# A selective-scan layer in which a quarter of the state readout moves from GpSimd to TensorE, and state sums become transposes

## The chip, the cores and the metric

The kernel runs on one core of a Trainium2 chip, in one launch. The metric is the device time in microseconds (us), the median of several runs. A profiled execution gives the trace from which all rows come.

## The reference

32 sequences of 256 tokens with 128 channels pass through four layers with a residual: linear attention, a gated feed-forward layer, a Mamba layer, and the feed-forward layer again. Only the Mamba layer is changed:

```python
dA = exp(delta[..., None] * A)                       # per channel d (256) and state n (16)
s = dA_t * s + dx_t[:, :, None] * B_t[:, None, :]    # scan over 256 tokens
y = einsum('bdn,bn->bd', s, B_t) + Dp * x_t          # readout
y = y * silu(z);  return y @ W_out
```

B appears twice: it drives the states, and it reads them out. delta, B, z and x come from matrix products, a convolution of four taps and a softplus.

## The kernel before, in words

A **unit** is two sequences, 512 columns; there are 16 units. In the Mamba layer (`mamba_layer`) channels lie on the 128 partitions in two halves (h), and time runs along the columns. The 16 states of each of the two halves are taken two at a time: **pair** k = 0 to 15 of a unit, 1024 columns in `states`, with eight such slots in rotation. Each pair goes through five steps, on four engines:

- ScalarE: `exps` (line 1149), two exponentials into `decay`, which lies in PSUM and has room for two pairs.
- **Drive**, dx times B: by GpSimd for pairs 0, 4, 7, 8 and 15 (line 864), by VectorE from a PSUM copy of dx for the eleven others (line 913).
- **Scan**: VectorE, one instruction of 1024 columns (line 923), in place in `states`.
- **Readout**: GpSimd multiplies the scanned pair by B again (line 870), in place.
- **Sum**: TensorE adds the two states into `ps_y` by products with the identity (`reduce`; all its products are recorded at line 970). After a half's eight pairs, VectorE multiplies `ps_y` by the gate (`take_y`, line 931).

Each engine runs a list of its own, written out by hand and in order, with semaphores between them. Everything else of the neighbouring units is hung on a **slot** k of that list. On VectorE: at slot k it drives pair k+2 and scans pair k; `take_y` of half 1 of the unit before at slot 3 and of half 0 at slot 11; `take_delta` (line 905) at 7 and 9; `add_out` (line 936) at 10. On ScalarE: at slot k the exponentials of pair k+1; then `silu` with two table loads (lines 1106 to 1117) at 2, `take_b` (1123) at 4, `copy_dx` (1140) at 5 and 14, `softplus_dt` (1130 to 1135) at 6 and 8, the normalisation (158) at 9, `copy_xt` (1096) at 11, `copy_z` (1102) at 12 and 13. On TensorE: at slot k the sum of pair k-2, and the products of the units ahead. On GpSimd: at slot k the drive of pair k+4 if it is one of its five, and the readout of pair k; `take_dx` (857) at 10. The SP queue copies B of each unit to DRAM and back, spread over all partitions, in four transfers of 1 MB (`spread_b`, line 838). Units 0, 1, 14 and 15 are written out; the twelve between are a loop with a body of four units.

A semaphore lets ScalarE write the exponentials of pair k only when the scan of pair k-2 has ended:

```python
after(act, scanned, u * NI + k - ND + 1)     # exps, ND = 2 pairs
dve.wait_ge(decay_ready, u * NI + k + 1)     # scan
dve.wait_ge(reduced, u * NI + (h + 1) * NJ)  # take_y
```

## Time and profile before

| | |
|---|---|
| median of 3 runs | 1312.22 us (1309.91 to 1312.49) |
| profiled execution, its own time | 1311.65 us |
| its span in the trace | 1309.9 us |
| instructions | 14848 |
| granted TensorE clock, mean | 0.955 |

In the tables of stages each row is a stretch: its length, then the busy time and count of instructions of TensorE's matmuls (PE), its weight loads (PEld), VectorE (DVE), ScalarE (ACT) and GpSimd (POOL), the granted TensorE clock as a share of 2.4 GHz, and the load on the DMA engines. In a timeline a row is one or more equal instructions in sequence: start, duration, engine, line, tiles; in brackets the idle time before it and what ended it. Matmul ends are modelled, so for TensorE distances from start to start say more than durations. Each float32 product appears as two matmul records, a transpose as one.

### The profile page before, as it was taken

What the parts mean: (1) busy time and instruction counts of PE and PEld (TensorE: products, weight loads), DVE (VectorE), ACT (ScalarE), POOL (GpSimd) and SP (SyncE); (2) the same over time, 40 slices, a digit from 0 to 9 for tenths busy, and PEclk for the clock granted to TensorE, in tenths of its full rate; (3) what the DMA queues carried; (4) which work ended last, traced back from release to release, by engine and by line L of the source; (5) the groups of instructions that cost most, each with busy time, mean ns of one, the idle gap of its engine ahead of it and who ended that gap; (6) DMA issues with size and microseconds to landing.
All of it is one profiled execution on the core that took longest, in us unless ns stands there. A gap on an engine that the chain in (4) does not pass through costs nothing. (4 is left out here: it accounts for less than half of the span.)

```text
span 1309.9 us, 14848 instructions
## 1 busy us (share of the span) xinstructions
PE 1121.7 (86%) x3680; PEld 592.4 (45%) x3680; DVE 1178.5 (90%) x1467; ACT 772.7 (59%) x1365; POOL 1151.3 (88%) x819
## 2 busy tenths in 40 slices
PE   5899999779688898988889889888888988987688
PEld 3676666657233343343333334334333333432366
DVE  4999999879289999999999999999999999899788
ACT  3544444377575756757566575765756657554295
POOL 5888878688189999999999999999999999999796
PEclk9999999979889998989989999998998999989989
DMA  5000000000040303113031130311303113030002
GB/s 179 1 1 0 0 0 0 1 1 2 33 188 39 129 0 130 77 54 130 1 129 77 54 129 0 129 69 62 130 0 129 74 56 129 1 129 0 1 33 97
DMA packets 14816, 78.37 MB, mean 60 GB/s; under 512 B 2848, under 2 KB 3616, under 8 KB 6432
## 3 DMA queue, kind: packets, MB, share of 16 engines
q1 hardware_dynamic: 14752, 77.70, 14.9%
q14 instruction: 47, 0.39, 0.1%
q8 instruction: 17, 0.28, 0.1%
HBM read 72.98 MB, written 4.72 MB: 59 GB/s over the span
## 5 line engine op out<-in xcount | busy, mean ns | idle before, releaser
L870 POOL TENSOR_TENSOR mamba_states<-mamba_states,mamba_b_all 128x1024 f32<-128x1024 f32 x256 | 597.9, 2362 | 31.8 <-DVE mamba_states L923 31.8
L923 DVE TENSOR_TENSOR_SCAN mamba_states<-mamba_decay,mamba_states 128x1024 f32<-128x1024 f32 x256 | 577.2, 2275 | 17.9 <-ACT mamba_decay L1149 17.9
L970 PE MATMUL mamba_ps_y<-mamba_states,ident 128*128 128x512 f32 x1024 | 498.6, 617 | 40.4 <-POOL mamba_states L870 40.3
L1149 ACT ACTIVATE mamba_decay<-mamba_delta,mamba_a_neg 128x510 f32<-128x510 f32 x512 | 331.1, 680 | 201.8 <-DVE mamba_states L923 199.4
L970 PEld LDWEIGHTS mamba_ps_y<-mamba_states,ident 128*128 128x128 f32 x1024 | 193.4, 196 | 304.9 <-issue 213.5
L913 DVE TENSOR_TENSOR mamba_states<-mamba_ps_dx,mamba_b_all 128x1024 f32<-128x1024 f32 x176 | 211.8, 1204 | 11.3 <-ACT mamba_ps_dx L1140 10.9
L864 POOL TENSOR_TENSOR mamba_states<-mamba_dx,mamba_b_all 128x1024 f32<-128x1024 f32 x80 | 188.9, 2361 | 0.2
L625 PE MATMUL att_ps_sum<-att_kv,att_triangle 128*128 128x288 f32 x512 | 142.5, 411 | 18.1 <-POOL att_kv L495 17.3
L495 POOL TENSOR_TENSOR att_kv<-att_qk,att_v_one 128x1152 f32<-128x1152 f32 x64 | 137.8, 2174 | 8.9 <-DVE att_qk L538 7.6
L625 PEld LDWEIGHTS att_ps_sum<-att_kv,att_triangle 128*128 128x128 f32 x512 | 91.6, 191 | 49.7 <-POOL att_kv L495 21.7
L970 PE MATMUL mamba_ps_y<-mamba_xc,mamba_d_diag 128*128 128x512 f32 x64 | 45.4, 798 | 70.4 <-DVE mamba_y_gated L931 70.4
L556 DVE TENSOR_REDUCE att_num_den<-att_prod 128x144 f32<-128x1152 f32 x64 | 91.0, 1422 | 12.4 <-ACT att_prod L719 11.2
L547 DVE TENSOR_TENSOR att_prod<-att_ps_sum,att_qk 128x576 f32<-128x576 f32 x128 | 94.3, 737 | 5.7 <-PE att_ps_sum L625 5.6
L377 ACT ACTIVATE ffn_xn<-x_res,ffn_shift,ffn_rstd 128x128 f32<-128x128 f32 x128 | 52.7, 483 | 29.9 <-POOL ffn_shift L247 29.9
L970 PE MATMUL mamba_bank_b<-mamba_xt,mamba_w_tap 128*128 128x512 f32 x128 | 59.8, 591 | 0.0
L970 PE MATMUL mamba_ps_t<-mamba_xt,mamba_w_tap 128*128 128x512 f32 x128 | 57.9, 594 | 0.0
L857 POOL TENSOR_TENSOR mamba_dx<-mamba_delta,mamba_xc 128x1024 f32<-128x1024 f32 x16 | 37.6, 2348 | 21.9 <-DVE mamba_delta L905 21.9
L158 ACT ACTIVATE att_xn<-x_res,att_shift,att_rstd 128x128 f32 (+1 forms) x64 | 26.3, 482 | 49.7 <-POOL att_shift L149 49.7
L510 POOL TENSOR_TENSOR att_att<-att_num_den,att_inv_den 128x256 f32<-128x256 f32 x32 | 20.2, 632 | 40.0 <-DVE att_inv_den L562 40.0
L970 PEld LDWEIGHTS mamba_ps_y<-mamba_xc,mamba_d_diag 128*128 128x128 f32 x64 | 11.6, 226 | 96.6 <-DVE mamba_y_gated L931 96.1
L613 PE MATMUL att_ps_qkv<-w_qkv,att_xt 128*128 128x384 f32 x128 | 49.4, 511 | 3.1 <-DVE att_qk L538 2.4
L1096 ACT COPY mamba_xt<-mamba_ps_t 128x512 f32<-128x512 f32 x16 | 9.4, 587 | 69.5 <-PE mamba_ps_t L167 69.5
(125 smaller groups left out, 1536.3 us busy)
## 6 DMA issues: line engine op xcount, KB each, us to landing
mamba_b_all<-b_rows SPq DMA_DIRECT2D x64, 1024.0 KB, 7.6
out_x<-x_res SPq DMA_DIRECT2D x16, 256.0 KB, 2.0
x_res<-in_x SPq DMA_DIRECT2D x1, 3584.0 KB, 13.2
x_res<-in_x SPq DMA_DIRECT2D x1, 512.0 KB, 3.6
conv_w<-in_conv_w SPq DMA_DIRECT2D x1, 512.0 KB, 4.7
b_rows<-mamba_b_t SPq DMA_DIRECT2D x16, 32.0 KB, 1.6
w_in<-in_W_in SPq DMA_DIRECT2D x1, 256.0 KB, 10.3
w_dt<-in_W_dt SPq DMA_DIRECT2D x1, 256.0 KB, 10.1
```

Of the source, the lines that this page charges most:

```text
L377: op = nc.scalar.activation(xn[:, u % 2, j * P:(j + 1) * P], unit(u, j * P, (j + 1) * P), ACT.Identity, bias=shift[:, u % NR, j:j + 1], sc ...
L495: nc.gpsimd.tensor_tensor(kv[:, s, t], k.broadcast_to([P, H, HE, HD]), v.broadcast_to([P, H, HE, HD]), ALU.mult).then_inc(kv_ready, 1)
L547: nc.vector.tensor_tensor(out, sums, q.unsqueeze(3).broadcast_to([P, NBK, HB, HE, HD]), ALU.mult).then_inc(prod_ready, 1)
L556: nc.vector.tensor_reduce(num_den[:, t], prod[:, t, :, :, 0:HD + t], AX_X, ALU.add).then_inc(reduced, 1)
L613: op = nc.tensor.matmul(ps_qkv[:, t, 0:3 * D], xt[:, par, j * P:(j + 1) * P], w_qkv[:], start=True, stop=True)
L625: op = nc.tensor.matmul(ps_sum[:, n % 2, b, 0:BC], triangle[:], kv[:, s, t, h:h + HB].rearrange("p h e d -> p (h e d)"), start=True, stop= ...
L864: nc.gpsimd.tensor_tensor(states[:, k % NSC], dx[:, ph % 2, h, :].unsqueeze(1).broadcast_to([P, GS, UC]), b_all[:, ph % 2, GS * j:GS * (j ...
L870: nc.gpsimd.tensor_tensor(states[:, k % NSC], states[:, k % NSC], b_all[:, ph % 2, GS * j:GS * (j + 1), :], ALU.mult).then_inc(read_out, 1)
L913: nc.vector.tensor_tensor(states[:, k % NSC], ps_dx[:].unsqueeze(1).broadcast_to([P, GS, UC]), b_all[:, ph % 2, GS * j:GS * (j + 1), :], A ...
L923: nc.vector.tensor_tensor_scan(flat, decay[:, k % ND].rearrange("p n s t -> p (n s t)"), flat, 0.0, ALU.mult, ALU.add).then_inc(scanned, 1)
L970: return nc.tensor.matmul(out, lhsT, rhs, start=start, stop=stop)
L1149: op = nc.scalar.activation(decay[:, k % ND, g, :, 1:SEQ], seqs(delta[:, ph % 2, h, :])[:, :, 1:SEQ], ACT.Exp, scale=a_neg[:, h, n:n + 1])
```

## The change

- **Lifted pairs.** Pairs 0, 1, 8 and 9 (a quarter of 16) are no longer multiplied by B on GpSimd. Pairs 0 and 1 lie interleaved in `states`: the four states of one time step are neighbours, so each drive and scan of these pairs steps by four elements (16 bytes); the same for 8 and 9. TensorE turns 128-column blocks (`lift`, 16 transposes for two pairs), ScalarE copies them out of PSUM (`copy_lift`, four copies of 512 columns), and TensorE multiplies them by `b_diag`, a block-diagonal matrix of B, with 32 output partitions each (`multiply`, 16 products). `b_diag` is filled by four more transfers a unit and masked by one GpSimd product of 512 columns (`mask_b`).
- **Sums by transposes.** `ps_y` now has time on the partitions. For the twelve other pairs `total` accumulates eight transposes of 128 columns instead of two products of 512. The gate z is made turned as well; y is turned back by `turn_y` and `copy_y` before the output product.
- **Drives.** GpSimd drives 0, 4, 7, 8, 11, 12 and 15, VectorE the other nine. `POOL_PLAN` gives the slots.
- **Scans by halves.** A scan is two instructions of 512 columns; `decay` holds three halves instead of four, since `ps_st` takes a bank.
- **Moved off VectorE.** delta's sum is done on TensorE (`sum_delta`) and copied by ScalarE (`copy_delta`); the residual is added on TensorE and copied by ScalarE (`copy_out`).
- **Other.** `silu` stands at slot 3, `take_y` at 2 and 10, `b_t`, `y_gated` have one buffer, `z_gate` three, `w_tap` is written over `conv_w`; the 16 units are written out with no loop. On TensorE `skip_term` (slots 2 and 10) starts a half's sum and waits for `take_y` of the half before; `turn_y` stands at 4 and 12, `b_matrix` at 5, `dt_matrix` at 6 and 7, `sum_delta` at 8 and 10, `project_out` at 9. On ScalarE `copy_y` stands at 4 and 12, `copy_dx` at 5 and 14, `take_b` at 6, `softplus_dt` at 7 and 9, `copy_delta` at 8 and 10, `copy_out` at 10, `copy_z` at 13 and 14.

```diff
-    ND, NSC = 2, 8
+    ND, NSC = 3, 8
-    POOL_DRIVES = (0, 4, 7, 8, 15)
+    LIFTED = (0, 8)
+    POOL_DRIVES = (0, 4, 7, 8, 11, 12, 15)
+    POOL_PLAN = {0: (4,), 3: (7,), 4: (8,), 7: (11,), 8: (12,), 11: (15,), 13: (NI,)}
-        decay = m.ps("decay", [P, ND, GS, SU, SEQ])
+        ps_st = m.ps("ps_st", [P, UC])
+        decay = m.ps("decay", [P, ND, SU, SEQ])
+        def pair(k):
+            if k not in QUAD_OF:
+                return states[:, k % NSC]
+            return quad(k).rearrange("p (t a g) -> p a g t", a=2, g=GS)[:, k % 2]
...
+                for i, g in enumerate(GROUPS):
+                    for r in range(QN):
+                        sp.dma_start(b_diag[r:P:QN, u % 2, i, :],
+                                     b_dram[u % 2, QN * g + r, :].partition_broadcast(TB)).then_inc(diag_loaded, 16)
...
             def scan(u, k):
-                nc.vector.tensor_tensor_scan(flat, decay[:, k % ND].rearrange("p n s t -> p (n s t)"), flat,
-                                             0.0, ALU.mult, ALU.add).then_inc(scanned, 1)
+                for g in range(GS):
+                    n = GS * (NI * u + k) + g
+                    dve.wait_ge(decay_ready, n + 1)
+                    flat = pair(k)[:, g]
+                    nc.vector.tensor_tensor_scan(flat, decay[:, n % ND].rearrange("p s t -> p (s t)"), flat,
+                                                 0.0, ALU.mult, ALU.add).then_inc(scanned, 1)
...
-                for g in range(GS):
-                    op = mm(ps_y[:], consts["ident"][:], states[:, k % NSC, g, :], False, j == NJ - 1 and g == GS - 1)
-                op.then_inc(reduced, 1)
+                for g in range(GS):
+                    for t in range(TU):
+                        op = add(ps_y[:, t * P:(t + 1) * P], states[:, k % NSC, g, t * P:(t + 1) * P],
+                                 consts["ident"][:], stop=k % NJ == NJ - 1 and g == GS - 1, turned=True)
+                op.then_inc(summed, 1)
+            def lift(u, q, t):
+                pe.wait_ge(scanned, (u * NI + k + 2) * GS)
+                after(pe, lift_copied, s)
+                for b in range(QN):
+                    c0 = (t * QN + b) * P
+                    op = nc.tensor.transpose(ps_st[:, b * P:(b + 1) * P], quad(k)[:, c0:c0 + P], consts["ident"][:])
+                op.then_inc(lifted, 1)
+            def multiply(u, q, t):
+                pe.wait_ge(lift_copied, s + 1)
+                pe.wait_ge(diag_ready, u * NG + i + 1)
+                for b in range(QN):
+                    c0 = t * P + b * TB
+                    op = add(ps_y[b * TB:(b + 1) * TB, t * P:(t + 1) * P], b_diag[:, u % 2, i, c0:c0 + TB],
+                             lifted_st[:, s % 2, b * P:(b + 1) * P])
+                op.then_inc(multiplied, 1)
...
+            for u in range(NU):
+                    if k % NJ == 2:
+                        skip_term(u, k // NJ)
+                    for q, k0 in enumerate(LIFTED):
+                        if k == k0 + 2:
+                            lift(u, q, 0)
+                            lift(u, q, 1)
+                        if k == k0 + 3:
+                            multiply(u, q, 0)
+                            lift(u, q, 2)
+                            multiply(u, q, 1)
+                            lift(u, q, 3)
+                        if k == k0 + 4:
+                            multiply(u, q, 2)
+                            multiply(u, q, 3)
...
+            def exps(u, k, g):
+                n = GS * (NI * u + k) + g
+                after(act, scanned, n - ND + 1)
...
+                    for g in range(GS):
+                        if k + 1 < NI:
+                            exps(u, k + 1, g)
+                        elif nxt:
+                            exps(u + 1, 0, g)
+                        for q, k0 in enumerate(LIFTED):
+                            if k == k0 + 2:
+                                copy_lift(u, q, g)
+                            if k == k0 + 3:
+                                copy_lift(u, q, GS + g)
+                    if k == 3 and nxt:
+                        silu(u + 1)
```

## Rows read from the trace of the kernel before

**Rows 1.** The profile's page: busy time of the engines, and the granted clock.
```profile
PE 1121.7 (86%) x3680; PEld 592.4 (45%) x3680; DVE 1178.5 (90%) x1467; ACT 772.7 (59%) x1365; POOL 1151.3 (88%) x819
...
PEclk9999999979889998989989999998998999989989
```
**Rows 2.** Table of stages: attention, first feed-forward, Mamba, second feed-forward.
```profile
0.00:237.00 237.00, 206.19 (x955) 152.89 (x956) 205.88 (x388) 105.86 (x243) 185.33 (x197) 1.00 0.07 25
237.00:332.00 95.00, 79.09 (x454) 60.38 (x452) 81.60 (x223) 56.53 (x126) 70.09 (x109) 0.89 0.00 1
332.00:1240.00 908.00, 780.33 (x1920) 335.75 (x1920) 831.78 (x667) 559.00 (x883) 840.33 (x418) 0.95 0.19 75
1240.00:1309.90 69.90, 56.09 (x352) 43.34 (x352) 59.21 (x192) 51.30 (x113) 55.53 (x96) 0.91 0.17 61
```
**Rows 3.** Table of stages: two units in sequence, from first scan to first scan.
```profile
695.23:747.40 52.17, 43.70 (x114) 18.87 (x113) 51.66 (x42) 34.75 (x56) 49.68 (x26) 1.00 0.20 81
747.40:804.37 56.97, 51.92 (x128) 22.54 (x127) 51.90 (x43) 34.78 (x56) 55.23 (x28) 0.94 0.19 74
```
**Rows 4.** Timeline of VectorE, slots 2 to 6 of a unit of 52.17 us.
```profile
701.92 2.26 DVE L923 TENSOR_TENSOR_SCAN mamba_states<-mamba_decay,mamba_states 128x1024 f32<-128x1024 f32 x1
704.10 0.66 DVE L931 TENSOR_TENSOR mamba_y_gated<-mamba_ps_y,mamba_z_gate 128x512 f32<-128x512 f32 x1
704.68 1.21 DVE L913 TENSOR_TENSOR mamba_states<-mamba_ps_dx,mamba_b_all 128x1024 f32<-128x1024 f32 x1
705.81 2.28 DVE L923 TENSOR_TENSOR_SCAN mamba_states<-mamba_decay,mamba_states 128x1024 f32<-128x1024 f32 x1
708.01 1.20 DVE L913 TENSOR_TENSOR mamba_states<-mamba_ps_dx,mamba_b_all 128x1024 f32<-128x1024 f32 x1
709.59 6.65 DVE L923 TENSOR_TENSOR_SCAN mamba_states<-mamba_decay,mamba_states 128x1024 f32<-128x1024 f32 x3 [0.38 <-ACT mamba_decay L1149]
```
**Rows 5.** Timeline of ScalarE, the same stretch.
```profile
703.35 1.28 ACT L1106 ACT_TABLE_LOAD   x1
704.64 0.69 ACT L1110 ACTIVATE mamba_xc<-mamba_ps_t,conv_b 128x512 f32<-128x512 f32 x1
...
708.17 2.52 ACT L1149 ACTIVATE mamba_decay<-mamba_delta,mamba_a_neg 128x510 f32<-128x510 f32 x4
711.23 0.57 ACT L1123 COPY mamba_b_t<-mamba_ps_t 16x512 f32<-16x512 f32 x1 [0.55 <-PE mamba_ps_t L970]
711.91 1.30 ACT L1149 ACTIVATE mamba_decay<-mamba_delta,mamba_a_neg 128x510 f32<-128x510 f32 x2
```
**Rows 6.** Table of stages, inside the unit of 56.97 us: around slot 11.
```profile
781.40:784.80 3.40, 1.18 (x3) 0.19 (x1) 3.40 (x3) 0.94 (x2) 2.08 (x1) 1.00 0.00 0
784.80:791.60 6.80, 5.45 (x7) 2.24 (x8) 6.80 (x7) 1.30 (x2) 6.60 (x3) 0.50 0.00 0
```
**Rows 7.** Timeline of that unit: TensorE's wait, and what VectorE waits for behind it.
```profile
786.15 2.08 PE L970 MATMUL mamba_ps_y<-mamba_xc,mamba_d_diag 128*128 128x512 f32 x2 [3.57 <-DVE mamba_y_gated L931]
...
794.10 2.29 DVE L923 TENSOR_TENSOR_SCAN mamba_states<-mamba_decay,mamba_states 128x1024 f32<-128x1024 f32 x1 [1.36 <-ACT mamba_decay L1149]
796.73 2.29 DVE L923 TENSOR_TENSOR_SCAN mamba_states<-mamba_decay,mamba_states 128x1024 f32<-128x1024 f32 x1 [0.34 <-ACT mamba_decay L1149]
799.91 1.23 DVE L913 TENSOR_TENSOR mamba_states<-mamba_ps_dx,mamba_b_all 128x1024 f32<-128x1024 f32 x1 [0.89 <-ACT mamba_ps_dx L1140]
```
**Rows 8.** Timeline of TensorE in the unit before: products of 512 and 128 columns, transposes.
```profile
705.78 3.60 PE L970 MATMUL mamba_ps_y<-mamba_states,ident 128*128 128x512 f32 x8
...
724.77 1.95 PE L970 MATMUL mamba_bank_b<-w_out,mamba_y_gated 128*128 128x128 f32 x16
...
734.59 0.60 PE L167 MATMUL mamba_ps_t<-ident,mamba_xn 128*128 128x128 f32 x4
```
**Rows 9.** Groups by line in the attention layer: ScalarE's copies out of PSUM.
```profile
L719 ACT COPY att_prod<-att_ps_carry 128x144 f32<-128x144 f32 x29 | 11.7, 403 | 0.6 <-PE att_ps_carry L641 0.6
L714 ACT COPY att_total_q<-att_ps_carry 128x272 f32<-128x272 f32 x29 | 11.2, 386 | 36.8 <-PE att_ps_carry L636 36.8
...
L697 ACT COPY att_xt<-att_ps_t 128x512 f32<-128x512 f32 x16 | 9.4, 587 | 3.0 <-PE att_ps_t L167 1.2
```
**Rows 10.** Timeline of GpSimd, six readouts in sequence.
```profile
715.39 13.94 POOL L870 TENSOR_TENSOR mamba_states<-mamba_states,mamba_b_all 128x1024 f32<-128x1024 f32 x6
```
**Rows 11.** Groups by line, first feed-forward layer: a GpSimd product of 512 columns.
```profile
L260 POOL TENSOR_TENSOR ffn_k_act<-ffn_relu_k 128x512 f32<-128x512 f32 x16 | 16.8, 1048 | 4.2 <-PE ffn_ps_v L356 4.2
```
**Rows 12.** Table of stages: five us in which B's transfers run.
```profile
715.00:720.00 5.00, 3.74 (x9) 1.44 (x8) 5.00 (x4) 4.44 (x8) 5.00 (x3) 1.00 1.01 421
```

More of the change, by code:

```diff
@@ L944, in body, with take_y @@
+            def take_y(u, h):
+                dve.wait_ge(summed, reads_to(u, h * NJ + NJ - 1))
+                dve.wait_ge(gate_ready, u + 1)
+                after(dve, y_turned, DI * u + h)
+                nc.vector.tensor_tensor(y_gated[:], ps_y[:], z_gate[:, u % NZ, h, :], ALU.mult).then_inc(y_taken, 1)
+            drive(0, 1)
+            for u in range(NU):
                 for k in range(NI):
[L945 to L946 removed]
@@ L1201, in load_later_weights @@
+                    if k == 14 and nxt2:
+                        copy_z(u + 2, 1)
+                    if k == 14 and nxt:
+                        copy_dx(u + 1, 0)
+            copy_y(NU - 1, 1)
+            copy_out(NU - 1)
 def load_later_weights(sp, ffn_w, mamba_w, d):
```

426 lines of the change are left out of this document (245 added, 181 removed).

## The prediction

> **What bounds the kernel now.** The page comes first: VectorE is busy 90% of the span, GpSimd 88%, TensorE 86% [rows 1]. Shares of a whole span hide stages, so the table of stages comes next: the change touches only the Mamba stage, 908 of 1310 us [rows 2]. Then the same table for two neighbouring units: 52.17 us and 56.97 us, 54.6 us on average [rows 3]; 16 of these are 873 us, and some 35 us are the layer's start and end. The reader should see two things there. VectorE is busy 51.7 to 51.9 us in both: it sets the shorter unit, with 0.5 us of waits. And the longer unit has a granted TensorE clock of 0.94 instead of 1.00. The table within that unit shows why: TensorE is busy only 1.18 of 3.40 us, and for the next 6.80 us the clock is at its lower level, 0.50 (1.2 instead of 2.4 GHz) [rows 6]. The timeline names the idle time, 3.57 us before the product that starts the second half's sum, which waits for `take_y`; behind it VectorE loses 1.36, 0.34 and 0.89 us, through ScalarE, whose copies wait for the late TensorE [rows 7]. About the same is lost again at the next unit's `take_y`, so that such a dip costs 56.97 - 52.17 = 4.8 us, every second unit. So there are three limits close together: VectorE's instructions, ScalarE's decays behind them, and TensorE when its clock has dropped.
>
> **VectorE's own work.** A drive goes from start to start in 5.81 - 4.68 = 1.13 us, a product of 512 columns in 0.58 us, a scan in 2.19 us ((6.65 - 2.28) / 2, from three in sequence) [rows 4]. Per unit the change takes away two drives (2.3 us), `take_delta` twice and `add_out` (3 x 0.58 = 1.7 us). It adds 16 instructions, since each scan becomes two: what an instruction costs beside its columns is 2 x 0.58 - 1.13 = 0.03 to 0.07 us, so 16 x 0.05 = 0.8 us (bounds 0.5 and 1.3). That leaves 51.7 - 2.3 - 1.7 + 0.8 = 48.5 us, 3.2 less.
>
> **Steps of 16 bytes.** Two of VectorE's drives (pairs 1 and 9) and four pairs' scans now step over four elements. The trace has no such instruction on VectorE. The nearest row is ScalarE's: copies of 512 and 272 columns take 587 and 386 ns, so 0.84 ns a column and 158 ns fixed; 144 columns should take 279 ns, and the copy into `att_prod`, whose elements lie 36 bytes apart, takes 403, so 1.70 ns a column, twice as much [rows 9]. For VectorE's drive, at 1.1 ns a column, I take twice the time: 2 x 1.1 = 2.2 us a unit. The scan already takes 2.1 ns a column, slower than the 1.7 of the slowed copy, so I take it as unhurt. The bounds are 0 (nothing slows) and 2.2 + 8 half scans x 1.1 = 11 us (scans slow as well). The Trainium skill, SBUF — State Buffer, section on the DMA port swizzle, says that the memory has lines of 16 bytes and that an access which crosses to a new line each time pays; by it a step of 16 bytes is paid for like the 36 bytes measured here, and by ScalarE's copy alone, had only larger steps been slow, this term would be zero.
>
> **ScalarE's decays.** Today at slot 2 `silu` holds ScalarE from 703.35 to 708.17, 4.82 us with two table loads [rows 5], and the scan of pair 4 waits 0.38 us for it [rows 4]. In the change the exponential of the last half before `silu` waits for the first half of scan 3 (three halves of room). From there: 0.05 to start, 0.62 for it, 0.55 for a `copy_lift`, 4.82, 0.72 until the next half is ready: 6.8 us. VectorE has to do meanwhile: half a scan 1.1, drive 1.13, two halves 2.2: 4.5 us. So a wait of 2.3 us before scan 5, of which 0.4 is there today. The same sum for the block at slot 9 (`softplus_dt` 2.5 us, normalisation 1.6 us) gives 0.4 us before scan 11, and for slots 14 and 15, where `copy_z` now stands ahead of `copy_dx`, 0.6 us before the drive of the next unit's pair 1. Together 3.3 us of waits where the unit of 52.17 us has 0.5. On ScalarE 13 copies are added, 13 x 0.5 = 6.4 us on 34.8 [rows 3], beside VectorE's work except where counted above.
>
> **GpSimd** goes from product to product in 13.94 / 6 = 2.32 us [rows 10]. Four readouts go, two drives come, `mask_b` costs 1.05 us [rows 11]: 4.6 - 1.05 = 3.6 us less than the mean of 52.5 [rows 3], 48.9 us. Followed it runs 2 to 5 us behind the scans and no longer sets the pace. Should its two stepped drives cost half more, 2.3 us, it would still be under VectorE's unit, and so they are costed at nothing.
>
> **TensorE.** A product record of 512 columns comes every 3.60 / 8 = 0.43 us, one of 128 every 0.11 us (1.95 for 16), a transpose every 0.11 us (0.60 for four, less the tail) [rows 8]. Removed: 64 records of 0.43, 27.5 us. Added: 96 transposes for sums 10.5, 32 for lifts 3.5, 8 for y 0.9, 64 records for `multiply` 7.0, six records of 512 columns 2.6: 24.5 us. So 3 us less of about 45, all of it beside VectorE; but the chain `take_y`, `skip_term`, `lift`, `copy_lift`, `silu` is new, with about 1 us of slack at slots 2 to 3.
>
> **The clock.** Two idle stretches of TensorE come out of the same hand schedule, each about 3 us, as long as the one of 3.57 [rows 7]: one between the last sum of a unit and `skip_term` (slots 1 to 2), one at slot 8, where `sum_delta` waits for the softplus. Each may now be followed by a dip; each dip doubles the chain behind it (`skip_term` 0.9, four lifts 1.8, two `multiply` calls 1.8 us) and so costs some 3 to 4.5 us. With a dip in every second unit or a little more I take today's mean of 2.4 us a unit, unchanged. Bounds: 0 (no dips), and 8 us (two in each unit).
>
> **Edges.** SP: four more transfers of 64 KB behind 4 MB that flow at 421 GB/s [rows 12], under 1 us; they start some 8 us later in the unit but are first needed at slot 13, 20 us on, the mask later. The loop's turns show no wait today, so writing units out saves nothing. Start and end: `sum_delta` and `copy_delta` twice, `turn_y`, `copy_y` and `copy_out` at the end: + 2 us (1 to 4).
>
> **The sum.** 48.5 + 2.2 + 3.3 + 2.4 = 56.4 us a unit against 54.6: 1.8 x 16 = 29 us, and 2 at the edges, less 3 because ScalarE's block is missing in the last units: 28 us. The profiled execution took 1311.65 us (span 1309.9, 1.75 us around it), 0.6 under the median: about 1339 us by both.
>
> **Rivals.**
> - *The clock stays up* (lifts and transposes fill the gaps, as TensorE's load is more evenly spread). For it: the gaps are a little shorter than 3.57 us; the shorter unit shows no dip at a similar gap. Then a unit is 54.0 us, or 51.8 if steps of 16 bytes also cost nothing: -8 and -43 us, so 1304 and 1269 us.
> - *Steps are free, the clock as today*: 54.2 us a unit, 1308 us, no change or slightly faster. Against it: the copy of 403 ns.
> - *TensorE at the lower clock for longer.* Place: slots 2 to 4 and 9 to 12, where transposes are most of its work. If `copy_lift` comes over 1 us late, `silu` and all decays behind it are late. With dips after both idle stretches in most units, 4 us more each: 58.5 to 60.5 us, 1375 to 1405 us. It decides once the clock in the Mamba stage falls below 0.90. The Trainium skill, TensorE: Matmul & The Clock Gate, part 4, says that transposes do not count as activity that keeps the clock up; by it this rival is likelier than my sum has it, and the trace, with four transposes in a row at most [rows 8], can't decide.
> - *Scans slow down too*: + 8.8 us a unit, some 1480 us. Against it: the scan's 2.1 ns a column.
> - *The change does not do what it says*: a quarter of the readouts would still be on GpSimd; the diff leaves no room for it.
>
> **How the numbers follow.** Main case 0.40; clock stays up 0.20; steps free 0.17; lower clock for longer 0.17; scans slow 0.03; other 0.03. The predicted time is that of the main case. From 1285 (inside the first rival) to 1392 us some 2 in 10 is left out. The main case alone: 1322 to 1356. A measurement can tell about 0.2%, 2.6 us. Faster: the first rival, most of the second, a little else: 0.33. Same: 0.07. Slower: 0.60.
>
> **What the profile would show.** Right: VectorE's stepped drives at about 2.3 us beside 1.2 for the others; half scans of about 1.2 us all alike; an idle of 2 to 2.5 us before the first half of scan 5 in each unit, ended by ScalarE's decay; `total` groups of eight transposes in 0.9 us; GpSimd under 50 us a unit; the clock in the Mamba stage at 0.93 to 0.95; 56 us from unit to unit. Wrong: stepped drives as fast as the others (then 2.2 us a unit come back), scans of pairs 0, 1, 8, 9 longer than the rest, a clock of 1.00 or below 0.90, or a wait at `take_y` as VectorE's longest.

## The result, and the profile after

The changed kernel takes 1381.6 us (median of 4, 1378.9 to 1385.3), the kernel before 1311.9 us beside it: ratio 1.0536, 95% interval 1.0509 to 1.0563, so it is 5.4% slower. The forecast had the direction, and the time lies inside its range, but of the 70 us that were lost it had only 27, and the third rival's time came in place of the main case's. The page of the profiled execution (span 1379.9 us) answers to [rows 1]:

```profile
PE 1097.5 (80%) x6336; PEld 754.7 (55%) x6336; DVE 1156.2 (84%) x1644; ACT 882.0 (64%) x1573; POOL 1101.6 (80%) x803
...
PEclk9999999798898989899898988989988898987889
```

TensorE's products, VectorE and GpSimd are busy for less time than before (ScalarE and the weight loads, PEld, for more), and the span is 70 us longer: the loss is waiting. The table of stages, for one unit from first scan to first scan and for seven stretches of the same unit (columns: time; busy time of TensorE, its weight loads, VectorE, ScalarE, GpSimd; granted clock; DMA share; GB/s):

```profile
723.20:781.70 58.50, 46.70 (x288) 30.43 (x286) 50.36 (x54) 41.53 (x68) 49.50 (x27) 0.88 0.19 78
723.20:727.40 4.20, 4.10 (x22) 2.52 (x20) 4.16 (x13) 1.38 (x2) 4.20 (x3) 1.00 0.00 0
727.40:730.70 3.30, 0.03 (x1) 0.04 (x1) 3.30 (x5) 1.32 (x2) 3.11 (x5) 1.00 0.00 0
730.70:742.00 11.30, 9.91 (x65) 6.55 (x66) 8.87 (x8) 6.95 (x12) 9.27 (x5) 0.55 0.00 1
742.00:752.40 10.40, 8.75 (x40) 4.50 (x40) 7.57 (x7) 7.95 (x12) 7.73 (x5) 1.00 0.06 17
752.40:755.70 3.30, 0.09 (x2) 0.04 (x1) 3.30 (x4) 3.22 (x6) 3.30 (x2) 0.93 0.98 395
755.70:758.60 2.90, 2.90 (x7) 1.76 (x8) 2.90 (x4) 1.93 (x4) 2.90 (x2) 0.50 1.00 421
758.60:781.70 23.10, 20.91 (x156) 15.02 (x155) 20.26 (x19) 18.78 (x34) 18.99 (x10) 1.00 0.19 79
```

Read the third and fourth line together: TensorE has nothing to do for 3.3 us, and through the next 11.3 us the clock is 0.55. The same again at slot 8, where `sum_delta` waits for the softplus: 3.3 us idle, then 0.50. Below, an idle stretch of TensorE is called a stretch, and the time at the lower clock behind it a **dip**. Against [rows 3], VectorE's 50.4 us stand in 58.5, and GpSimd's 49.5 set nothing. The timeline shows what the first dip costs, from `skip_term` to the scan of pair 5 (columns as in [rows 4]):

```profile
730.67 1.50 PE L1006 MATMUL mamba_ps_y<-mamba_d_diag,mamba_xc 128*128 128x128 f32 x8 [3.37 <-DVE mamba_y_gated L982]
731.96 1.06 PE L1081 MATMUL mamba_ps_st<-ident,mamba_states 128*128 128x128 f32 x4
...
733.05 0.59 ACT L1273 COPY mamba_lifted_st<-mamba_ps_st 128x512 f32<-128x512 f32 x1 [2.30 <-PE mamba_ps_st L1081]
...
734.91 0.59 ACT L1273 COPY mamba_lifted_st<-mamba_ps_st 128x512 f32<-128x512 f32 x1 [0.67 <-PE mamba_ps_st L1081]
...
738.61 0.59 ACT L1273 COPY mamba_lifted_st<-mamba_ps_st 128x512 f32<-128x512 f32 x1 [0.67 <-PE mamba_ps_st L1081]
739.22 1.28 ACT L1217 ACT_TABLE_LOAD   x1
...
744.04 1.30 ACT L1281 ACTIVATE mamba_decay<-mamba_delta,mamba_a_neg 128x510 f32<-128x510 f32 x2
744.83 2.34 DVE L974 TENSOR_TENSOR_SCAN mamba_states<-mamba_decay,mamba_states 128x512 f32<-128x512 f32 x2 [5.25 <-ACT mamba_decay L1281]
...
749.31 2.04 DVE L962 TENSOR_TENSOR mamba_states<-mamba_ps_dx,mamba_b_all 128x1024 f32<-128x1024 f32 x1
751.18 2.32 DVE L974 TENSOR_TENSOR_SCAN mamba_states<-mamba_decay,mamba_states 128x512 f32<-128x512 f32 x2
753.41 1.20 DVE L962 TENSOR_TENSOR mamba_states<-mamba_ps_dx,mamba_b_all 128x1024 f32<-128x1024 f32 x1
```

Four lifts and four copies go to and fro over one bank of PSUM, one round in 1.86 us (733.05 to 734.91); `silu`'s table load stands behind the fourth, the next exponential behind `silu`, and VectorE waits 5.25 us for it, where the kernel before has 0.38 [rows 4]. The last rows show a stepped drive, 2.04 us, beside a plain one, 1.20.

### The profile page after: what moved, and what is told of

It is laid out like the page before. It is cut to its first block and busy times, and to the rows that moved or that the text cites. A ratio compares the mean times of both kernels' runs of the same rounds, so it can differ in the third digit from the quotient of the medians.

```text
span 1379.9 us, 19917 instructions
## 1 busy us (share of the span) xinstructions
PE 1097.5 (80%) x6336; PEld 754.7 (55%) x6336; DVE 1156.2 (84%) x1644; ACT 882.0 (64%) x1573; POOL 1101.6 (80%) x803
## 5 line engine op out<-in xcount | busy, mean ns | idle before, releaser
L974 DVE TENSOR_TENSOR_SCAN mamba_states<-mamba_decay,mamba_states 128x512 f32<-128x512 f32 x512 | 594.2, 1205 | 95.3 <-ACT mamba_decay L1281 94.8
L923 POOL TENSOR_TENSOR mamba_states<-mamba_states,mamba_b_all 128x1024 f32<-128x1024 f32 x192 | 451.9, 2371 | 145.4 <-DVE mamba_states L974 115.7
L1006 PE MATMUL mamba_ps_y<-ident,mamba_states 128*128 128x128 f32 x1536 | 230.7, 302 | 45.2 <-POOL mamba_states L923 43.4
L1006 PEld LDWEIGHTS mamba_ps_y<-ident,mamba_states 128*128 128x128 f32 x1536 | 196.6, 157 | 127.5 <-POOL mamba_states L923 98.9
L917 POOL TENSOR_TENSOR mamba_states<-mamba_dx,mamba_b_all 128x1024 f32<-128x1024 f32 x112 | 266.1, 2377 | 0.1
L1081 PE MATMUL mamba_ps_st<-ident,mamba_states 128*128 128x128 f32 x512 | 104.0, 339 | 50.4 <-ACT mamba_lifted_st L1273 49.7
L1273 ACT COPY mamba_lifted_st<-mamba_ps_st 128x512 f32<-128x512 f32 x128 | 75.1, 587 | 88.9 <-PE mamba_ps_st L1081 88.5
L1081 PEld LDWEIGHTS mamba_ps_st<-ident,mamba_states 128*128 128x128 f32 x512 | 72.1, 173 | 79.2 <-issue 64.3
L1006 PEld LDWEIGHTS mamba_ps_y<-mamba_d_diag,mamba_xc 128*128 128x128 f32 x256 | 38.7, 231 | 55.2 <-DVE mamba_y_gated L982 54.7
L1006 PE MATMUL mamba_ps_y<-mamba_lifted_st,mamba_b_diag 128*32 128x128 f32 x1024 | 63.9, 336 | 3.2 <-ACT mamba_lifted_st L1273 2.2
L1003 PE MATMUL mamba_bank_b<-mamba_xt,conv_w 128*128 128x512 f32 x128 | 59.9, 592 | 0.0
```

The lines of the kernel that those rows point to most:

```text
L917: nc.gpsimd.tensor_tensor(pair(k), dx[:, u % 2, h, :].unsqueeze(1).broadcast_to([P, GS, UC]), b_all[:, u % 2, GS * j:GS * (j + 1), :], ALU ...
L923: nc.gpsimd.tensor_tensor(states[:, k % NSC], states[:, k % NSC], b_all[:, u % 2, GS * j:GS * (j + 1), :], ALU.mult).then_inc(read_out, 1)
L974: nc.vector.tensor_tensor_scan(flat, decay[:, n % ND].rearrange("p s t -> p (s t)"), flat, 0.0, ALU.mult, ALU.add).then_inc(scanned, 1)
L1003: return nc.tensor.matmul(out, lhsT, rhs, start=start, stop=stop)
L1006: return nc.tensor.matmul(out, lhsT, rhs, start=start, stop=stop, is_transpose=turned, skip_group_check=True)
L1081: op = nc.tensor.transpose(ps_st[:, b * P:(b + 1) * P], quad(k)[:, c0:c0 + P], consts["ident"][:])
```

## The experiments

Beside each time stands the mean unit (first scan of the first unit to first scan of the last, over 15) and how much of it the clock spends at its lower level; both from the timeline of the profiled execution. Waits are the idle times in brackets, unless another measure is named. The reference of the ratios is the kernel before, run beside each (1310.1 to 1311.9 us).

| kernel | median us | ratio to before (95%) | unit us | at 1.2 GHz us |
|---|---|---|---|---|
| before | 1310.1 to 1311.9 | | 54.4 | 4.4 |
| after | 1381.6 | 1.051 to 1.056 | 58.7 | 13.8 |
| e1 both stretches filled | 1337.0 | 1.019 to 1.022 | 55.5 | 0.6 |
| e11 the same, with transposes | 1337.4 | 1.018 to 1.022 | 55.6 | 0.9 |
| e2 first stretch filled | 1353.2 | 1.030 to 1.034 | 56.7 | 4.8 |
| e15 convolution into the first | 1367.1 | 1.042 to 1.047 | 57.7 | 9.2 |
| e10 sums as products | 1382.0 | 1.052 to 1.056 | 58.6 | 0.3 |
| e13 e1, dx copied first | 1330.7 | 1.013 to 1.017 | 55.0 | 0.4 |
| e4 no steps of 16 bytes | 1347.9 | 1.021 to 1.034 | 56.4 | 11.4 |
| e5 no steps, both filled | 1315.2 | 1.002 to 1.004 | 54.2 | 0.7 |
| e3 silu at slot 1 | 1343.6 | 1.025 to 1.028 | 56.0 | 13.3 |
| e9 silu at slot 1, both filled | 1352.1 | 1.030 to 1.035 | 56.7 | 9.3 |
| e6 no lifts | 1341.1 | 1.021 to 1.025 | 56.0 | 10.9 |
| e7 no lifts, four halves | 1319.2 | 1.004 to 1.008 | 54.2 | 11.0 |
| e12 e7, dx copied first | 1319.5 | 1.004 to 1.008 | 54.3 | 10.4 |
| e14 e12, tail shortened | 1306.7 | 0.996 to 0.998 | 53.7 | 10.5 |
| e8 before, stretch filled | 1312.6 | 1.001 to 1.003 | 54.5 | 1.3 |
| e16 before, convolution moved | 1305.0 | 0.992 to 0.997 | 53.9 | 3.9 |
| e17 before, both edits | 1313.0 | 1.001 to 1.004 | 54.4 | 2.3 |
| e18 before, e8 and a drive moved | 1293.4 | 0.985 to 0.989 | 53.1 | 1.7 |

**The clock.** Six product records of 512 columns, whose result nobody reads, go into each idle stretch:

```
+            def fill(n, copies):
+                after(pe, lift_copied, copies)
+                for i in range(n):
+                    mm(ps_st[:], consts["ident"][:], w_in[:], True, True)
 slot 1, after total:        +  fill(3, u * NQ * TU)
 slot 8, before sum_delta:   +  fill(3, u * NQ * TU + TU)
```

> The changed kernel with six extra matmul records of 512 columns (2.6 us) in each of TensorE's two long idle stretches of a unit, after the last sum at slot 1 and ahead of sum_delta at slot 8; they write a PSUM bank that is free there, and nothing reads them. Theory A, the lower clock on the chain take_y, skip_term, lift, copy_lift, silu costs 3 us before scan 5 and most of the wait at take_y: granted clock in the Mamba stage 0.99 to 1.00, the wait before scan 5 falls from 5.3 us to 2.0 to 2.6 us, 1310 to 1330 us in all. Theory B, the chain is slow because one PSUM bank passes back and forth between TensorE and ScalarE, whatever the clock: the wait stays over 4 us, 1365 to 1390 us.

> The changed kernel with only the first of the two idle stretches (before skip_term) filled by six records of 512 columns; that at slot 8 stays open. Theory: the wait before scan 5 falls to 3.2 us (2.0 us a unit), and the rest of the clock's 3.2 us a unit, at take_y and scans 11 to 14, stays: 56.5 to 57.2 us a unit, 1350 to 1362 us. Rival: the second stretch's dip alone costs nothing, since VectorE catches up: 1335 to 1342, as with both filled.

With both filled the clock is 1.00 in the unit, VectorE waits 3.12 us before scan 5 where it waited 5.25, and 44.6 us are back. Theory A came, but short: it had 2.0 to 2.6 us for that wait and 1310 to 1330 us. Below are the unit, two rounds of lift and copy, and the wait:

```profile
769.50:825.00 55.50, 46.37 (x300) 29.38 (x299) 50.25 (x53) 41.60 (x68) 49.40 (x25) 1.00 0.20 82
...
771.65 0.59 ACT L1281 COPY mamba_lifted_st<-mamba_ps_st 128x512 f32<-128x512 f32 x1 [0.21 <-PE mamba_ps_st L1086]
772.14 0.70 ACT L1289 ACTIVATE mamba_decay<-mamba_delta,mamba_a_neg 128x510 f32<-128x510 f32 x1
773.05 0.59 ACT L1281 COPY mamba_lifted_st<-mamba_ps_st 128x512 f32<-128x512 f32 x1 [0.21 <-PE mamba_ps_st L1086]
...
780.65 4.57 DVE L974 TENSOR_TENSOR_SCAN mamba_states<-mamba_decay,mamba_states 128x512 f32<-128x512 f32 x4 [3.12 <-ACT mamba_decay L1289]
```

With only the first filled 28 us are back, 2.0 a unit, as forecast; the second is worth the other 16 (`take_y` at slot 10 waits 0.9 to 2.1 us again), 1.2 a unit. So the lower clock costs 3.2 us a unit. In e11 the stretches are filled with transposes:

```
-                for i in range(n):
-                    mm(ps_st[:], consts["ident"][:], w_in[:], True, True)
+                for i in range(8 * n):
+                    nc.tensor.transpose(ps_st[:, i % TU * P:(i % TU + 1) * P], w_in[:, 0:P], consts["ident"][:])
```

> As the kernel with both idle stretches filled by six records of 512 columns, but filled with 24 transposes of 128 columns each, which take the same 2.6 us in each stretch. Theory (any work in the stretch keeps the clock up): as the filled kernel, 1337 us within 5 us, no time at the lower clock. Rival (transposes don't count as activity): as the changed kernel or worse, 1370 to 1390 us with a clock of 0.88 to 0.91.

The same time, and the clock stays up as well:

```profile
704.50:760.00 55.50, 46.46 (x335) 32.46 (x334) 50.25 (x53) 41.60 (x68) 49.42 (x26) 1.00 0.21 82
```

Transposes here do as well as products. The Trainium skill, TensorE: Matmul & The Clock Gate, part 4, has it that a transpose doesn't count as TensorE being busy in the same way, beside a duration for bf16; these float32 transposes kept the clock at 1.00, so this case disagrees, and what the prediction weighed with it falls. In e10 the sums are products with the identity (`turned=True` left out of `total`), two records each for one:

```
-  consts["ident"][:], stop=k % NJ == NJ - 1 and g == GS - 1, turned=True)
+  consts["ident"][:], stop=k % NJ == NJ - 1 and g == GS - 1)
```

> The changed kernel with one argument gone: the sums of the twelve read-out pairs are products with the identity (two records of 128 columns each) and no longer transposes (one record). Everything else stays, the lifts and turns of y as transposes too. It gives TensorE 96 x 0.11 = 10.5 us more to do in a unit. Theory (the clock falls after the two idle stretches, whatever TensorE did before them): the stretch before skip_term shrinks by at most 0.9 us, so at least the dip at slot 8 stays, the clock is 0.88 to 0.93, and the time is 1375 to 1395 us (more work at the lower clock). Rival (it is transposes, which don't count as activity, that the clock drops with): the clock rises to 0.95 or more, and VectorE's wait before scan 5 falls to 3.2 us as in the filled kernel: 1335 to 1350 us.

Each forecast was half right. The time is the theory's, but the clock is not: 1.00 in the unit. The clock and the wait before scan 5 (3.1 us) are the rival's, but not its time.

```profile
722.10:780.80 58.70, 51.68 (x384) 38.78 (x384) 50.53 (x54) 41.76 (x68) 49.42 (x26) 1.00 0.20 78
```

The sums' 10 us of added work shorten both stretches (1.64 us is the longest idle time left in the unit). VectorE's wait before scan 5 is that of e1, and in exchange it waits 0.75 and 1.31 us at the two `take_y` and 1 us more before scan 14, for a TensorE that is late with the sums. What the clock gave back, the added work took. e10 alone would also fit a rule that transposes let the clock fall; e11 is what speaks against it. In e15 a call moves, so that 1.7 us of real work lie in the first stretch:

```
-                    if k == 0 and nxt:
+                    if k == 1 and nxt:
                         conv(u + 1, 1, (2, 3))
```

> The changed kernel with the same call moved from slot 0 to slot 1, behind the last sum, into the idle stretch of 3.4 us before skip_term. No work is added or left out. Theory: the first stretch is short enough, the clock stays up through skip_term and the lifts, and VectorE's wait before scan 5 falls from 5.2 to 3.2 us; the second stretch and its dip stay (0 to 1 us at take_y): 56 to 57 us a unit, 1345 to 1360 us, clock 0.93 to 0.95. Rival: both dips matter little by themselves, and with the first closed the second grows longer: 1370 us or more.

A gain of 14 us, less than the 28 of e2 and than forecast (1345 to 1360 us): in some units the first dip is gone (wait 3.1 us), in others it comes (4.4 to 5.5 us), and the second stays.

**Steps of 16 bytes.** `pair()` leaves out the interleaving; the readout of the lifted pairs is then not the reference's. Alone, and with the stretches filled:

```
-            return quad(k).rearrange("p (t a g) -> p a g t", a=2, g=GS)[:, k % 2]
+            return states[:, k % NSC]
```

> The changed kernel with the four lifted pairs lying in states like the others, so that their drives and scans step by one element (the transposes then turn other elements than the block-diagonal product needs, so the readout of these pairs is not the reference's). VectorE's two stepped drives should fall from 1.87 us to 1.11 us from start to start: if VectorE sets the pace there, 0.76 x 2 x 16 = 24 us less, 1357 us. If the waits take the gain up, 0 to 8 us less. The scans stay at 1.11 us in either case.

> The changed kernel with the two idle stretches of TensorE filled as before, and the lifted pairs written and scanned without the step of 16 bytes (four whole rows of 512 columns instead of the interleaved order, so that the readout of the lifted pairs is that of other columns: this part of the output is not the reference's). It measures the step by itself at the upper clock. Theory: VectorE's two stepped drives take 0.75 us more each than the plain ones, 1.5 us a unit, and GpSimd's two do not set the pace: 55.5 - 1.5 = 54.0 us a unit, 1313 us (1308 to 1320). Rival A: the scans' waits on ScalarE take the room that the drives leave (a faster drive only makes the scan behind it wait longer): 1328 to 1337. Rival B: the step costs elsewhere too (GpSimd's drives, TensorE's reads for the lift), under 1305.

At the upper clock the undisturbed units go from 55.50 to 54.05 us, 1.45 us for two drives, 0.73 each, and the kernel from 1337 to 1315 us, as forecast. This and the 2.04 beside the 1.20 us above (1.87 and 1.11 from start to start) agree. Alone (e4) the edit gave 34 us where 24 were forecast, but its four runs spread over 18 us; in its trace `take_y` at slot 10 waits 0.7 us instead of 1.3, so part of that may be the clock's account and not the step's. The half scans, stepped or not, last alike (1.18 to 1.25 us for all 512).

**ScalarE's chain.** The silu block goes ahead of the copies of the lifts; alone, and with the stretches filled:

```
-                    if k == 3 and nxt:
+                    if k == 1 and nxt:
                         silu(u + 1)
```

> The changed kernel with silu of the next unit at slot 1 instead of slot 3, ahead of the lift copies. Theory A (the block of 4.8 us always costs VectorE some 2.3 us because there is room for three halves only, and the rest of the 5.3 us is the chain at the lower clock): the wait moves, 2 to 2.5 us before scan 3 or so, and 1 to 2 us stay at scans 4 and 5: 1 to 2 us less a unit, 1350 to 1368 us. Theory B (the passing back and forth sets the wait alone): two full waits, 1375 us or more.

> The changed kernel with both edits at once: six extra product records of 512 columns in each of TensorE's two idle stretches of a unit (into the bank of the lifts, overwritten before anything reads it), and ScalarE's silu block at slot 1 instead of slot 3. Theory: the two costs are separate. The filled kernel took 55.5 us a unit with 3.2 us of it VectorE's wait before scan 5, and the clock at its upper level throughout; with silu moved, the chain take_y, skip_term, lift, copy_lift no longer stands ahead of silu, and the waits of slots 3 to 6 (3.7 us in the moved kernel at the lower clock) fall to about 1.5 us: 53.5 to 54 us a unit, 1305 to 1315 us, clock 0.96 or more. Rival: silu at slot 1 collides with the decays of scans 3 to 6 wherever it stands, as ScalarE's 4.8 us block is longer than the room of three halves, so that the waits stay at 3 us or more: 1330 to 1340 us. Second rival: with silu at slot 1 the clock falls although the stretches are filled (mean under 0.94), over 1335 us.

Alone it gives 38 us back, more than the 14 to 32 forecast, with as much time at the lower clock (13.3 us a unit): the lifts' copies no longer stand in front of `silu`, and 3.6 us of waits at scans 3 to 6 take the place of the 5.3. With the filling it was to give more, and gave 15 us less than the filling alone. The trace shows why: the lifts now wait for their copies behind `silu`, and a new stretch of 3.56 us before them (662.2 to 665.8 us) is followed by 10.2 us at the lower clock. The theory for e9 was wrong, and its second rival came (over 1335 us, the clock under 0.94): filling must follow the schedule. In e13 (e1 and this) the copy of dx comes first at slot 14:

```
+                    if k == 14 and nxt:
+                        copy_dx(u + 1, 0)
                     if k == 14 and nxt2:
                         copy_z(u + 2, 1)
-                    if k == 14 and nxt:
-                        copy_dx(u + 1, 0)
```

> The kernel with both idle stretches filled by products, and the copy of dx ahead of the second copy of z at slot 14. Theory: the wait of 1.0 us before the drive of the next unit's pair 1 goes and none takes its place: 54.5 us a unit, 1320 to 1324 us. Rival: the wait moves to the scans of slots 0 to 2, which then wait for a decay that comes no earlier: 1335 to 1338 us.

Half of it came: the wait before that drive fell from 0.92 to 0.42 us, and 6 us are back instead of the 13 to 17 forecast.

**What the lifts cost.** Everything of the change except the lifts, then with the bank of the lifts as fourth half of decay:

```
-    LIFTED = (0, 8)
+    LIFTED = ()
-    POOL_DRIVES = (0, 4, 7, 8, 11, 12, 15)
+    POOL_DRIVES = (0, 4, 7, 8, 15)
 e7 too:
-    ND, NSC = 3, 8
+    ND, NSC = 4, 8
```

> The change without its main part: no pair is lifted (no diagonal B, its transfers or its mask, no multiply, all 16 readouts on GpSimd, GpSimd's drives as in the kernel before), while the rest of the change stays: units written out, sums by transposes with is_transpose, delta summed on TensorE, y turned on TensorE, decays in three halves instead of four. Theory: the lifts with their copies and the stepped drives cost more than GpSimd's readouts did; without them the unit is 54 to 55.5 us (GpSimd again at 52.5, VectorE at 51.7 - 1.7 + 0.8 = 50.8 us busy, waits behind three halves of decay of 1 to 3 us), and the clock stays low for a while only if the transposes are what the clock drops with: 1305 to 1335 us with a clock of 0.93 to 0.97. Rival: the parts around the lifts (three halves, transposes for sums) cost most, and the lifts were a gain: 1360 us or more, with a clock under 0.92.

> As the kernel without lifts, but with the bank of the lifts given to the decays: four halves, as much room as in the kernel before. What is left of the change is that units are written out, the sums are transposes, delta and the residual are summed on TensorE, and y is turned there. Theory: the third half of room missing cost 1 to 1.5 us a unit, so it is 15 to 25 us faster than the one without lifts, about 1295 to 1315 us, the kernel before or a little faster (VectorE's 1.7 us of dropped products against 0.8 us for scans in halves). Rival: four halves make no difference, since GpSimd at 52.5 us a unit sets the pace in both: within 5 us of each other.

Both forecasts were too fast (1305 to 1335 and 1295 to 1315 us), and e6's rival, by which the lifts are a gain, is out: without lifts 40 of the 70 us are back. The other 30 belong to the rest of the change, and 22 of them to the missing half of decay. e6 waits 1.88 us before scan 5 in nearly every unit, e7 not at all:

```profile
949.06 4.57 DVE L970 TENSOR_TENSOR_SCAN mamba_states<-mamba_decay,mamba_states 128x512 f32<-128x512 f32 x4 [1.88 <-ACT mamba_decay L1277]
```

So a wait of 1.9 us comes with three halves alone; the 1.2 us up to e1's 3.1 are put down to the copies' rounds, by a difference between two kernels and not a test of its own. Both kernels keep 11 us a unit at the lower clock, without a single lift. e7 waits 3.1 us before a drive; e12 takes that away with the swap of e13, and e14 also moves the convolution as e15 does and, behind `z_matrix(u + 2, 0)`, fills the stretch at slot 12:

```
+            def fill(n, u):
+                after(pe, y_copied, DI * u + 1)
+                for i in range(n):
+                    mm(bank_b[:], consts["ident"][:], w_in[:], True, True)
```

> The kernel without lifts and with four halves of decay, and in ScalarE's order of slot 14 the copy of dx stands ahead of the copy of the second half of z. In the kernel without that swap VectorE waits 3.2 us before the drive of the next unit's pair 1, for copy_dx behind copy_z behind z_matrix at the lower clock behind the sum of pair 11 behind GpSimd's readout. Theory: that wait goes; GpSimd, busy 52.5 us a unit, takes over with VectorE (50.6 busy plus 1 to 1.5 of waits): 52.6 to 53.2 us a unit against 54.6, 1288 to 1300 us, faster than the kernel before. Rival: GpSimd or TensorE at the lower clock paces it already, and the wait moves to take_y: 1312 to 1322 us.

> The kernel without lifts, with four halves of decay and dx copied first, with two edits on TensorE: six records of 512 columns fill the idle stretch of 3.6 us at slot 12 (into the bank of the gate's second half, overwritten by it), and the convolution's second half goes from slot 0 to slot 1, behind the last sum. Theory: the stretch of the lower clock (10.2 us a unit) goes, TensorE's tail up to the last sum is 2 + 1.9 us shorter, take_y's wait of 4.1 us falls under 0.5, and GpSimd at 52.5 us sets the pace: 52.5 to 53 us a unit, 1280 to 1290 us, faster than both kernels. Rival: GpSimd's readouts wait for scans that wait at silu, so the unit stays at 54 us or more: over 1300 us.

In e12 the rival came: the wait is at `take_y`, 4.0 us, and the time is the same. So it isn't the drive that paces it; that wait ends with TensorE's sums behind GpSimd's readouts. In e14 2.2 us of it are left in most units, and 12.8 us are gained, not the 30 to 40 forecast: the stretch at slot 12 was filled, but 10.5 us a unit stay at the lower clock, in dips of 3.4 and 10.2 us at other places, and its rival came (over 1300 us).

**The kernel before.** Its own stretch at slot 10 filled, the convolution moved to slot 1, and both:

```
 e8, e17:
+                    if k == 10 and not last:
+                        pe.wait_ge(delta_ready, DI * (u + 2))
+                        for i in range(3):
+                            mm(bank_a[:], consts["ident"][:], w_in[:], True, True)
 e16, e17:
-                    if k == 0 and not last:
+                    if k == 1 and not last:
                         conv(u + 1, 1, (2, 3))
```

> The kernel before, with six extra matmul records of 512 columns (2.6 us) in TensorE's idle stretch at slot 10, ahead of the wait for take_y; they write the bank of the transposes that follow, and nothing reads them. Theory A (its dips cost 4.8 us in every second unit): the granted clock in the Mamba stage is 1.00, each unit takes 52.2 us, 1272 to 1282 us. Theory B (the lower clock is only seen where TensorE waits anyway): within 5 us of 1312 us.

> The kernel before with one call moved: the second half of the convolution of the next unit's second channel half (1.9 us of TensorE) goes from slot 0, where it stands ahead of the last sum, to slot 1 behind it. Theory (TensorE's tail up to the last sum sets take_y; the short unit's lack of a wait is only the other side of the long one's): take_y's wait of up to 2.5 us goes in every unit, the convolution lies in the idle stretch behind take_y's sums, and so the stretch is short enough for the clock to stay up: 52.5 to 53.2 us a unit, 1280 to 1292 us. Rival (GpSimd's own 52.5 us and its readout of pair 15 set take_y, not TensorE's convolutions): the wait stays and the time is 1308 to 1314 us. Second rival: silu, two slots on, waits for the later convolution, and the decays of slots 3 to 5 come late: over 1318 us.

> The kernel before with two edits: six records of 512 columns in TensorE's idle stretch at slot 10 (as in the kernel before with that stretch filled, 1312.6 us, where VectorE waits 2.5 us at the first take_y of each unit), and the second half of the convolution moved from slot 0 to slot 1, behind the last sum (1305 us by itself). Theory: with the clock up and 1.9 us off TensorE's tail, the wait of 2.5 us falls to 0.6 us in each unit: 52.3 to 52.8 us a unit, 1280 to 1290 us, faster than both kernels. Rival: GpSimd, at 52.5 us busy and late with its readout of pair 15, sets take_y: the wait stays over 1.5 us, and the time is 1300 to 1310 us.

In e8 theory B came: with most of the dips gone it is no faster, as VectorE waits 2.1 to 4.0 us at the first `take_y` of every full unit. Here is one with no dip:

```profile
694.70:748.80 54.10, 48.99 (x128) 21.20 (x127) 51.72 (x43) 34.87 (x56) 52.32 (x27) 1.00 0.20 78
```

e16 gains 0.5%, e17 nothing, and no forecast for either came. In e17 `silu` waits for the moved convolution (scan 4 waits 0.95 us in place of 0.38), and in two units of three a dip after pair 12's late readout adds 1.5 us. What sets the unit is seen if it is cut elsewhere, from `take_y` to `take_y`, in the timeline of the kernel before:

```profile
758.78 0.69 DVE L931 TENSOR_TENSOR mamba_y_gated<-mamba_ps_y,mamba_z_gate 128x512 f32<-128x512 f32 x1 [2.44 <-PE mamba_ps_y L970]
...
782.64 2.27 DVE L923 TENSOR_TENSOR_SCAN mamba_states<-mamba_decay,mamba_states 128x1024 f32<-128x1024 f32 x1
...
785.00 2.36 POOL L870 TENSOR_TENSOR mamba_states<-mamba_states,mamba_b_all 128x1024 f32<-128x1024 f32 x1 [1.52 <-DVE mamba_states L923]
787.31 2.35 POOL L857 TENSOR_TENSOR mamba_dx<-mamba_delta,mamba_xc 128x1024 f32<-128x1024 f32 x1
...
796.53 9.32 POOL L870 TENSOR_TENSOR mamba_states<-mamba_states,mamba_b_all 128x1024 f32<-128x1024 f32 x4
...
811.09 1.88 PE L970 MATMUL mamba_ps_y<-mamba_states,ident 128*128 128x512 f32 x4
...
813.22 0.67 DVE L931 TENSOR_TENSOR mamba_y_gated<-mamba_ps_y,mamba_z_gate 128x512 f32<-128x512 f32 x1
```

A ring over three engines, where each part starts when the one before ends: VectorE from `take_y` (758.78) to the end of scan 10, 26.2 us; GpSimd through six products to the end of readout 12 (798.91), 13.9; TensorE through four sums and the convolutions to the next `take_y` (813.22), 14.3: 54.4 us. From one such `take_y` to the next it is 54.2 to 55.0 us in all 13 units counted, in those of 52.17 and of 56.97 us alike. VectorE waits 2.4 us for TensorE at this `take_y` in every second unit only; in the others the 2.6 us lost behind the dip [rows 7] stand in the place of that wait. In e8 the units without a dip take 54.22 us, so the dip, which lies beside GpSimd's part, costs some 0.4 us a unit and not 4.8 in every second. In three of those 13 units e8 has a new dip of 3.4 us behind readout 12, inside TensorE's part, and they take 55.77: there a dip does cost, 1.55 us. The test of the ring is to shorten GpSimd's part: e18 is e8 with one drive behind readout 12.

```
-                    if k + 4 - NI in POOL_DRIVES and not last:
-                        drive(u + 1, (ph + 1) % 4, k + 4 - NI)
+                    if k + 3 - NI in POOL_DRIVES and not last:
+                        drive(u + 1, (ph + 1) % 4, k + 3 - NI)
```

> The kernel before with the idle stretch at slot 10 filled (1312.6 us by itself) and one call of GpSimd one place later: the drive of the next unit's pair 0 stands behind the readout of pair 12 instead of ahead of it. Theory: the unit of the kernel before is a ring over three engines: VectorE from take_y to the end of scan 10 (26.2 us), GpSimd from there through six products to the end of readout 12 (13.9 us), TensorE from there through four sums and the convolutions to the next take_y (14.1 us), 54.2 us together. With the drive moved, GpSimd's part is five products, 11.6 us: the ring takes 51.9 us, VectorE's own 51.7 to 52.2 and GpSimd's 52.4 take over: 52.3 to 52.8 us a unit, 1280 to 1290 us, faster than both kernels. Rival: TensorE's part isn't tied to readout 12 but to the later ones (13 to 15, which come no earlier), so it grows by what GpSimd's shrinks: 1308 to 1315 us.

1293.4 us, 1.3% faster than the kernel before (ratio 0.985 to 0.989) and the best of all kernels. GpSimd's part is 11.6 us, as expected, and TensorE's part stays at 14.1 in units without a dip, so the rival, by which it grows, is out. Nine of the 15 units take 51.3 to 53.0 us,

```profile
690.00:742.50 52.50, 48.89 (x126) 21.21 (x125) 51.47 (x40) 34.42 (x56) 52.27 (x27) 1.00 0.20 81
```

and the others 53.6 to 55.2. There TensorE waits 2.6 us for readout 12 in a stretch that isn't filled, and a dip of 3.4 us follows inside its part of the ring (from 765.0 us):

```profile
763.74 2.56 PE L970 MATMUL mamba_ps_y<-mamba_states,ident 128*128 128x512 f32 x4 [2.63 <-POOL mamba_states L870]
```

From `take_y` to `take_y` the units with that dip take 53.6 to 54.5 us, those without 52.4 to 52.8. That accounts for what is missing from the 1280 to 1290 expected; filling this stretch as well was not tried.

## Why the prediction was off

- **VectorE's own work**: right in sum. It is busy 50.3 us a unit in e1, where 48.5 + 2.2 = 50.7 were taken. Two half scans take 2 x 1.114 us from start to start against 2.19, so the split costs 0.6 us, not 0.8; the stepped drives cost 1.5 us, not 2.2.
- **Steps of 16 bytes**: the mechanism was right, the scan unhurt. The Trainium skill, SBUF — State Buffer, section on the DMA port swizzle, has a penalty for each access in a new line of 16 bytes: VectorE's drives show it (1.87 us from start to start for 1.11), the scans and GpSimd's drives don't.
- **ScalarE's decays, the largest miss**: the step that failed is the sum of waits, taken as 3.3 us. At full clock (e1) they are 5.2 us: 3.1 before scan 5 where 2.3 was taken, 1.2 before scans 11 to 14 where 0.4 was, 0.9 before the drive of the next pair 1 where 0.6 was. For scan 5 the prediction let the chain start at an exponential and put one `copy_lift` on it. Without any copy that chain gives 1.9 us (e6), so its sum was sound; but with the lifts it starts at `take_y`, with four copies in rounds of 1.40 us even at full clock. 1.9 us a unit, 30 us.
- **The clock**: both idle stretches were named in the right places and with the right length, but the term was taken as 2.4 us, "today's mean, unchanged", for a dip in every second unit at 3 to 4.5 us each. Both dips come in nearly every unit and are worth 2.0 and 1.2 us (e2, e1): 3.2 us, 0.8 more. That the term came so near is luck, too few dips at too high a price. And "today's mean" was no cost: [rows 3] was read as a good pace of 52.17 us and a loss of 4.8 us, while both units are the same ring of 54.4 us, and filling the stretch gives nothing (e8).
- **The reference**: 51.7 of work, 0.5 of waits and 2.4 for the clock add up to the 54.6 us of the unit before by the way they were read, not because they pace it. So 54.6 stood there as the right number for the wrong reason.
- **GpSimd not the pace**: right for the changed kernel, 49.5 us busy of 58.5. For the kernel before it was read as a busy share; its six products in sequence are a quarter of the ring there.
- **TensorE's load**: 46.7 us busy of 58.5, no bound by itself; but "all of it beside VectorE" failed, through the clock and through the rounds of lift and copy. One term was too high: `multiply` was taken as 64 records of 0.11 us, 7.0 us. In e1 its records for the four column blocks start 7 ns apart, and a whole call of eight takes at most 0.36 us to the next product's start, 2.9 us a unit.
- **The sum**: 56.4 + 1.9 (waits) + 0.8 (clock) - 0.4 (own work) = 58.7 us, as measured. Against 54.4 that is 64 us over 15 units; of the other 6, 3.8 lie ahead of the first scan and 2.3 in the last unit and behind it (2 were taken).
- **Rivals**: the third, the lower clock for longer, describes what the clock did (both places, a stage clock of 0.88, under its 0.90), and its 58.5 to 60.5 us and 1375 to 1405 us hold what was measured. In part that is luck, as its price wasn't the clock's alone: with the clock up the time would still be 1337, not the first rival's 1304, for ScalarE's waits. The first rival was mispriced by the same waits. The second had VectorE's drives at no cost, and they cost 1.5 us (e5).

Settled by runs: 3.2 us a unit for the clock, 1.45 for the steps, 40 us for all that belongs to the lifts. In the kernel without lifts the third half missing costs 1.8 us a unit (e6 against e7, 22 us in all). Shown only by traces: the copies' 1.2 us and the 1.2 us before scans 11 to 14. Not tried: the changed kernel with a fourth half beside the lifts, since `ps_st` has taken that bank, or with a second bank for the lifts.

## What to carry to other kernels

Cut a pipeline's period at the instruction that closes the loop over the engines, and add up the ring (here `take_y`: 54.4 us, while no engine is busy for more than 52.5 on average). A short unit beside a long one need not be the pace without a disturbance and the pace with one. An idle stretch of TensorE costs only where the work at the lower clock behind it is on the chain: fill it in a run of its own before a term is taken from it, and find where TensorE idles then, since in e9, e14 and e18 the dips came back elsewhere. And work moved to an engine with time to spare still costs what its copies and banks take from the chain of the engine that isn't loaded, here ScalarE at 64% busy.

## What the runs showed of the hardware

- 24 float32 transposes of 128 columns in each idle stretch kept the unit's clock at 1.00 as six product records of 512 did (1337.4 and 1337.0 us).
- Columns 16 bytes apart: VectorE's product of 1024 from 1.11 to 1.87 us, its scan of 512 unchanged at 1.114, GpSimd's drives 2.34 to 2.44 us with and without.
- e10 and the changed kernel take the same time within 0.1%, with a mean clock of 0.98 and 0.90 over the span: the clock alone is no measure of the loss.
- Four products that write 32 output partitions each, all of them different, started 7 ns apart (`multiply` in e1); products with 128 output partitions and as many columns come every 0.11 us.
